# Three constant words behind each row of scores instead of memsets over found values, and the second norm's aggregation on GpSimd

### What does this kernel compute?

```python
q, k, v = heads(norm(x) @ wq.T + bq), heads(c @ wk.T + bk), heads(c @ wv.T + bv)
scores = einsum('bhqd,bhkd->bhqk', q, k) / sqrt(16)
vals, idx = top_k(where(mask, scores, neg), 64)        # of 77
probs = softmax(full(neg).at[idx].set(vals))
x = x + tanh(g_xattn) * (heads_back(probs @ v) @ wo.T + bo)
y = norm(x)                                            # second norm
for yt in y:                                           # 4 steps, over the batch index
    f, i = sigmoid(yt @ wf.T + c @ uf.T + bf), sigmoid(yt @ wi.T + c @ ui.T + bi)
    c = f * c + i * tanh(yt @ wc.T + c @ uc.T + bc)
out = x + tanh(g_ffn) * tanh(y @ wo2.T + c @ uo.T + bo2)
```

### What does the change do?

- Rows of `neg` grow from 77 to 80 words; the last three hold FILL (2^127), written once. The first MAX8 of each head reads all 80 and so finds the three and five scores; everything else reads the first 77. The two memsets of each slot go, with their waits.
- The first MAX8 is signalled in two parts (12 heads, 4 heads), and the replacements begin after the first part.
- `bn_aggr` of the second norm leaves VectorE, except for the last two tiles; GpSimd joins the two halves of the statistics with four operations more per tile.
- In the tail the output product of the last state uses the full f32 state and halved f32 weights (two products a half in place of six), so the split of the doubled state into a high and a low part is left out.
- The warm-up operand shares the memory of another tile.

```diff
-        neg = sb("neg", [P, 2, H, NK])
+        neg = sb("neg", [P, 2, H, NF])        # NF = NK + 16 - DROP = 80
...
+            def joined_deviation(t):
+                pool.wait_ge(ln2_stat, t + 1)
+                nc.gpsimd.tensor_tensor(apart2[:, 0:1], st2[:, 1:2], st2[:, 4:5], ALU.subtract)
+                nc.gpsimd.tensor_tensor(both2[:], st2[:, 1:3], st2[:, 4:6], ALU.add)
+                nc.gpsimd.tensor_scalar(apart2[:, 1:2], apart2[:, 0:1], apart2[:, 0:1], 0.25, ALU.mult, ALU.mult)
+                nc.gpsimd.tensor_scalar(ve2[:], both2[:, 1:2], 1.0 / D, apart2[:, 1:2], ALU.mult, ALU.add)
+                nc.gpsimd.tensor_scalar(ve2[:], ve2[:], EPS, None, ALU.add)
+                nc.gpsimd.tensor_tensor(rs2[:], ve2[:], minus_half[:], ALU.pow)
+                nc.gpsimd.tensor_scalar(nm2[:], both2[:, 0:1], rs2[:], -0.5, ALU.mult, ALU.mult)
...
-                    done = nc.vector.max(top[:, h], neg[:, u, h])
+                    done = nc.vector.max(top[:, h], neg[:, u, h, 0:NF if top is top1 else NK])
...
-                    largest(top1, u, range(H)).then_inc(top1_in, 1)
+                    largest(top1, u, range(FIRST_HEADS)).then_inc(top1_in, 1)
+                    largest(top1, u, range(FIRST_HEADS, H)).then_inc(top1_in, 1)
...
-                    hold(dve, held, top1_in, t + 1)
+                    dve.wait_ge(top1_in, 2 * t + 1)
...
-                if there(t - 2):
-                    hold(dve, held, ln2_stat, t - 1)
-                    nc.vector.bn_aggr(mv2[:], st2[:]).then_inc(ln2_var, 1)
...
-                    dve.wait_ge(top2_in, 2 * t + 1)
-                    nc.vector.memset(top2[:, 0:CUT, DROP - 8:8], -BIG).then_inc(top2_cut, 1)
...
-                    nc.vector.memset(top2[:, CUT:H, DROP - 8:8], -BIG).then_inc(top2_cut, 1)
...
-            finish(2, 0)
-            state_low(3)
...
-            last_high(3)
...
+            def out_last_state(dst):
+                pe.wait_ge(last_state_in, 2)
+                pe.wait_ge(half_w_in, 2)
+                c = (IB - 1) * 2 * P
+                for uu in range(2):
+                    last = products(dst[:, uu * D:(uu + 1) * D],
+                                    [(state[:, kk, c + uu * P:c + (uu + 1) * P], half_w[:, kk, :]) for kk in range(KD)],
+                                    start=False, skip_group_check=True)
+                return last
```

More of the change, by code:

```diff
@@ L55 @@
 BIG = 2.0 ** 126
+FILL = 2.0 ** 127
+NF = NK + 16 - DROP
 EPS = 1e-5
@@ L105 @@
 BEFORE_STATS = 4
-CUT = 12
 PART = (2, 2, 0, 1)
@@ L171, in build @@
         nm1, nm2 = sb("nm1", [P, T]), sb("nm2", [P, 1])
-        warm = sb("warm", [P, 4 * P], BF16)
+        both2, apart2 = sb("both2", [P, 2]), sb("apart2", [P, 2])
         st2, mv2, ve2, rs2 = sb("st2", [P, 6]), sb("mv2", [P, 2]), sb("ve2", [P, 1]), sb("rs2", [P, 1])
@@ L193, in build @@
         last_yTh, last_yTl = sb("last_yTh", [P, KD, 2, P], F32R), sb("last_yTl", [P, KD, 2, P], F32R)
+        warm = last_yTh[:].rearrange("p k u n -> p (k u n)").bitcast(BF16)[:, 0:4 * P]
         stage = hpre[:].rearrange("p i u d -> p (i u d)")
@@ L218, in build @@
         bo_high, bo_mid = spare[:, 0, 2 * D:5 * D // 2].bitcast(BF16), spare[:, 0, 5 * D // 2:3 * D].bitcast(BF16)
+        half_w = kept[:, 1].rearrange("p h n -> p (h n)")[:, 0:KD * D].rearrange("p (k d) -> p k d", k=KD)
         s_ps = ps("s_ps", [P, 3, 512])
@@ L247, in build @@
         score_ps, raw_in, neg_in = sem("score_ps"), sem("raw_in"), sem("neg_in")
-        min_in, top1_in, left_in, top2_in, top2_cut, kept_in = (
-            sem("min_in"), sem("top1_in"), sem("left_in"), sem("top2_in"), sem("top2_cut"), sem("kept_in"))
+        min_in, top1_in, left_in, top2_in, kept_in = (
+            sem("min_in"), sem("top1_in"), sem("left_in"), sem("top2_in"), sem("kept_in"))
         mag_in = sem("mag_in")
@@ L264, in build @@
         last_gate_ps, last_gate_done, out_in_ps = sem("last_gate_ps"), sem("last_gate_done"), sem("out_in_ps")
-        last_u_ps = sem("last_u_ps")
+        last_u_ps, half_w_in = sem("last_u_ps"), sem("half_w_in")
+        last_var = sem("last_var")
+        ln2_joined, ln2_apart, ln2_var_in = sem("ln2_joined"), sem("ln2_apart"), sem("ln2_var_in")
         last_old_part, last_input_part, last_state_in = (
@@ L358, in inverse_deviation @@
             def inverse_deviation(t, mv, ve, rs, nm, var_in, eps_in, rs_in, rstd, applied):
-                hold(pool, held, var_in, t + 1)
+                pool.wait_ge(var_in, t + 3 - T)
                 nc.gpsimd.tensor_scalar(ve[:], mv[:, 1:2], EPS, None, ALU.add).then_inc(eps_in, 1)
@@ L366, in inverse_deviation @@
                 nc.gpsimd.tensor_scalar(nm[:], mv[:, 0:1], rs[:], -1.0, ALU.mult, ALU.mult).then_inc(rstd, 1)
+            def joined_deviation(t):
+                pool.wait_ge(ln2_stat, t + 1)
+                nc.gpsimd.tensor_tensor(apart2[:, 0:1], st2[:, 1:2], st2[:, 4:5], ALU.subtract).then_inc(ln2_apart, 1)
+                nc.gpsimd.tensor_tensor(both2[:], st2[:, 1:3], st2[:, 4:6], ALU.add).then_inc(ln2_joined, 1)
+                pool.wait_ge(ln2_apart, 2 * t + 1)
+                nc.gpsimd.tensor_scalar(apart2[:, 1:2], apart2[:, 0:1], apart2[:, 0:1], 0.25, ALU.mult, ALU.mult
+                                        ).then_inc(ln2_apart, 1)
+                pool.wait_ge(ln2_joined, t + 1)
+                pool.wait_ge(ln2_apart, 2 * t + 2)
+                nc.gpsimd.tensor_scalar(ve2[:], both2[:, 1:2], 1.0 / D, apart2[:, 1:2], ALU.mult, ALU.add
+                                        ).then_inc(ln2_var_in, 1)
+                pool.wait_ge(ln2_var_in, t + 1)
+                nc.gpsimd.tensor_scalar(ve2[:], ve2[:], EPS, None, ALU.add).then_inc(ln2_eps, 1)
+                pool.wait_ge(ln2_eps, t + 1)
+                at_least(pool, yhat_in, t)
+                nc.gpsimd.tensor_tensor(rs2[:], ve2[:], minus_half[:], ALU.pow).then_inc(rs2_in, 1)
+                pool.wait_ge(rs2_in, t + 1)
+                nc.gpsimd.tensor_scalar(nm2[:], both2[:, 0:1], rs2[:], -0.5, ALU.mult, ALU.mult).then_inc(rstd2, 1)
             def weights_low(ns):
@@ L447, in from_least @@
                 at_least(pool, min_in, s)
-                nc.gpsimd.tensor_tensor(neg[:, v], neg[:, v],
+                nc.gpsimd.tensor_tensor(neg[:, v, :, 0:NK], neg[:, v, :, 0:NK],
                                         negmin[:, v].rearrange("p (h o) -> p h o", o=1)
@@ L482, in slot @@
                 if there(t - 2):
-                    inverse_deviation(t - 2, mv2, ve2, rs2, nm2, ln2_var, ln2_eps, rs2_in, rstd2, yhat_in)
+                    joined_deviation(t - 2)
                 if u == 0 and t + 8 in range(ON_ACT, T):
@@ L577, in deviation @@
             def deviation(t):
-                inverse_deviation(t, mv2, ve2, rs2, nm2, ln2_var, ln2_eps, rs2_in, rstd2, yhat_in)
+                inverse_deviation(t, mv2, ve2, rs2, nm2, last_var, ln2_eps, rs2_in, rstd2, yhat_in)
             pipeline(pool, slot, FIRST, IT - 1, BEGIN, END)
@@ L585, in _ @@
             residual(T - 3)
-            deviation(T - 3)
+            joined_deviation(T - 3)
             bias_rows()
@@ L600, in _ @@
             deviation(T - 1)
+            pool.wait_ge(kept_in, T)
+            nc.gpsimd.tensor_tensor(half_w, wfh[:, 7].bitcast(F32), wfl[:, 7].bitcast(F32), ALU.add).then_inc(half_w_in, 1)
+            pool.wait_ge(half_w_in, 1)
+            nc.gpsimd.tensor_scalar(half_w, half_w, 0.5, None, ALU.mult).then_inc(half_w_in, 1)
         @block.vector
@@ L641, in least @@
                 dve.wait_ge(raw0_in, n + 1)
-                nc.vector.tensor_reduce(negmin[:, 0, h0:h1], neg[:, 0, h0:h1], AX.X, ALU.min, negate=True
+                nc.vector.tensor_reduce(negmin[:, 0, h0:h1], neg[:, 0, h0:h1, 0:NK], AX.X, ALU.min, negate=True
                                         ).then_inc(min0_in, 1)
-            nc.vector.memset(warm[:], 0.0).then_inc(warm_set, 1)
+            nc.vector.memset(warm, 0.0).then_inc(warm_set, 1)
+            nc.vector.memset(neg[:, :, :, NK:NF], FILL)
             for s in range(2):
@@ L674, in take_out @@
                 for h in heads:
-                    done = nc.vector.match_replace(dst[:, u, h], top[:, h], neg[:, u, h], -BIG)
+                    done = nc.vector.match_replace(dst[:, u, h, 0:NK], top[:, h], neg[:, u, h, 0:NK], -BIG)
                 return done
@@ L683, in slot @@
                         done = largest(top1, 0, range(h0, h1))
-                    done.then_inc(top1_in, 1)
+                    done.then_inc(top1_in, 2)
                     set_up_values(0)
@@ L703, in slot @@
                     take_out(neg, top1, u, range(BEFORE_STATS, BEFORE_STATS + 3))
-                if there(t - 2):
-                    hold(dve, held, ln2_stat, t - 1)
-                    nc.vector.bn_aggr(mv2[:], st2[:]).then_inc(ln2_var, 1)
                 if there(t):
-                    take_out(neg, top1, u, range(BEFORE_STATS + 3, H)).then_inc(left_in, 1)
```

(42 more changed lines are left out.)

### Where does the old version spend its time?

One profiled execution on the slowest core, in us unless ns is written; L12 is line 12 of the kernel. 1 busy time (PEld: TensorE's weight loads), 2 busy tenths in 40 slices (PEclk: granted clock), 3 DMA queues, 4 the chain that ended last, 5 costly groups with the idle time before them and its releaser, 6 DMA issues.

```text
span 479.2 us, 12235 instructions
## 1 busy us (share of the span) xinstructions
PE 452.1 (94%) x3314; PEld 390.1 (81%) x3317; DVE 457.7 (96%) x3346; ACT 331.3 (69%) x751; POOL 325.6 (68%) x441
## 2 busy tenths in 40 slices
PE   8987769999999999999999999999999999989993
PEld 4545548898888898988988888889898888879992
DVE  4899999999999999999999999999999999996696
ACT  4578538787768778677877786886767676655653
POOL 5996746778676858586776778685867666768200
PEclk9979988999999999999999999999999999999999
DMA  8920000000000000000000000000000000000135
GB/s 280 312 88 0 2 1 2 2 1 2 1 3 1 2 1 3 1 2 2 3 1 2 1 1 2 2 1 1 3 2 1 1 2 2 1 1 2 47 111 197
DMA packets 12884, 13.07 MB, mean 27 GB/s; under 512 B 1168, under 2 KB 12688, under 8 KB 12816
## 3 DMA queue, kind: packets, MB, share of 16 engines
q1 hardware_dynamic: 12384, 12.25, 8.0%
q10 hardware_dynamic: 432, 0.05, 0.1%
HBM read 8.10 MB, written 4.19 MB: 26 GB/s over the span
## 4 chain that ended last, share of the span: by engine, by line
DVE 79%; PE 7%; POOL 5%; issue 3%; ACT 2%; DMA 1%; SPq 0%; DVEq 0%; POOLq 0%; ACTq 0%
DVE top L669 25%; DVE neg L675 20%; DVE kept L675 19%; DVE negmin L714 8%; DVE st L701 2%; PE g_ps L1329 2%; PE c_ps L1405 1%; DVE hpre L754 1%; PE s_ps L1329 1%; DVE xres L761 1%; DVE rden L726 1%; DMA xres<-x_dram 1%; POOL kbd L390 1%; POOL xres L437 1%; PE pt_ps L1291 1%
## 5 line engine op out<-in xcount | busy, mean ns | idle before, releaser
L669 DVE MAX8 top<-neg 128x8 f32<-128x77 f32 x1024 | 150.1, 224 | 0.0
L675 DVE MATCH_REPLACE8 neg<-top,neg 128x77 f32<-128x77 f32 x512 | 107.9, 223 | 0.0
L675 DVE MATCH_REPLACE8 kept<-top,neg 128x77 f32<-128x77 f32 x512 | 107.2, 225 | 0.1
L448 POOL TENSOR_TENSOR neg<-neg,negmin 128x1232 f32<-128x1232 f32 x31 | 69.7, 2250 | 33.1 <-DVE negmin L714 33.0
L1405 PE MATMUL c_ps<-vbd,probT 128*128 128x51 f32 (+2 forms) x640 | 75.1, 274 | 0.0
L1405 PEld LDWEIGHTS c_ps<-vbd,probT 128*128 128x128 f32 (+1 forms) x640 | 73.9, 192 | 0.4
L941 ACT ACTIVATE probT<-pt_ps,escale 128x512 f32<-128x512 f32 x64 | 44.0, 695 | 28.4 <-PE pt_ps L1291 28.4
L1443 PE MATMUL s_ps<-kbd,qT 64*128 64x154 f32 (+2 forms) x320 | 55.9, 403 | 0.0
L1291 PE MATMUL pt_ps<-ident,kept 128*128 128x128 f32 x320 | 47.3, 278 | 6.6 <-ACT kept L1012 3.7
L443 POOL TENSOR_TENSOR xres<-xres,attn 128x256 f32<-128x256 f32 x31 | 22.9, 737 | 43.5 <-ACT attn L1004 42.4
L1443 PEld LDWEIGHTS s_ps<-kbd,qT 64*128 64x128 f32 (+1 forms) x320 | 34.0, 194 | 19.9 <-issue 14.9
(11 more groups left out here) (250 smaller groups left out, 1186.9 us busy)
## 6 DMA issues: line engine op xcount, KB each, us to landing
xres<-x_dram SPq DMA_DIRECT2D x16, 256.0 KB, 4.6
out_dram<-xres SPq DMA_DIRECT2D x16, 256.0 KB, 2.2
hpre<-w_ffn_dram SPq DMA_DIRECT2D x1, 2048.0 KB, 11.8
hpre<-w_attn_dram SPq DMA_DIRECT2D x2, 256.0 KB, 4.3
brow<-brows_dram SPq DMA_DIRECT2D x1, 384.0 KB, 5.4
hpre<-ctxT_dram SPq DMA_DIRECT2D x1, 308.0 KB, 3.6
wa<-w_attn_dram SPq DMA_DIRECT2D x1, 256.0 KB, 4.7
wa<-w_attn_dram SPq DMA_DIRECT2D x8, 32.0 KB, 5.6
```

Source lines behind the costliest of these rows:

```text
L448: nc.gpsimd.tensor_tensor(neg[:, v], neg[:, v], negmin[:, v].rearrange("p (h o) -> p h o", o=1) .broadcast_to([P, H, NK]), ALU.add).then_i ...
L669: done = nc.vector.max(top[:, h], neg[:, u, h])
L675: done = nc.vector.match_replace(dst[:, u, h], top[:, h], neg[:, u, h], -BIG)
```

### What were the times without the change?

| | |
|---|---|
| time, median of 3 runs | 481.29 us (480.56 to 482.29) |
| the profiled execution's own time | 480.9 us |
| its span | 479.2 us |
| mean granted clock of TensorE | 0.984 |
| busy: TensorE, VectorE | 452.1 us (94%), 457.7 us (96%) |
| busy: ScalarE, GpSimd | 331.3 us (69%), 325.6 us (68%) |
| chain that ended last, by engine | VectorE 79%, TensorE 7%, GpSimd 5% |
| GpSimd's small operations of the second norm (L361, L366), mean | 227 ns, 264 ns |
| GpSimd's idle before the shift of `neg` (L448), x31 | 33.1 us |
| VectorE's idle before MAX8 (L669) and replacements (L675), as the profile lists it | 0.0 us and 1.1 us |

### What happened to the run time?

New time over old: 0.9954, so close to no change.

The changed kernel takes 479.08 us (median of 7 runs, 478.45 to 479.62) against 481.29 us before (480.56 to 482.29). The ratio is 0.9954, with a 95% interval of 0.9944 to 0.9964: faster by 0.46%, or 2.2 us, where 7.2 us were forecast. The time lies outside the stated range. Device times scatter by about a microsecond between executions; the profile is of the one that took 478.45 us.

The account below looks back on a forecast made before the run. The prediction took VectorE, 96% busy, to set the pace of the slots, with TensorE nearly full. From 481.3 us it took 6.6 us for slots and 1.1 us for the tail, added 0.5 us for TensorE: 474.1 us, range 470.8 to 477.8 us.

Parts of the forecast that it names:

- What leaves VectorE: VectorE's pipeline slots: split signal, aggregation and memsets, less three added words, save about 0.22 us a slot, 6.6 us over 30.
- What TensorE gives back: Pipeline turns: TensorE waits 0.5 us a turn for magnitudes, about VectorE's gain; half a microsecond off for turns it limits.
- The tail: After the last state: high part (0.64 us) and low part (0.70 us) leave, f32 products may run longer; 1.1 us saved.
- GpSimd, the way to a slower end: Pipeline: longer norm and later shift delay context's division and normed rows, about 0.7 us a turn, 484 us; slower: chance 0.05.

### Why was the prediction wrong?

**The main cause of the measured outcome.** The pipeline handles one tile of 128 rows a slot, and two slots make a turn. The change took 0.20 us out of each of VectorE's slots, but a turn has a second loop, TensorE's own work with its round trip through ScalarE, that takes 26.13 us. VectorE's turn was 26.29 us before and could be 25.90 us; it became 26.13 us, so 0.16 of 0.39 us came through. Leaving four of TensorE's matmuls out of each turn brought the changed kernel to 475.2 us, and did nothing to the kernel before (481.5 us beside 481.06 us). Changing only the order of two ScalarE operations, all work kept, brought the changed kernel to 475.1 us, ratio 0.9872 to the kernel before.

**What leaves VectorE: right.** The forecast summed the split signal, the aggregation, the two memsets and three more words in the first MAX8s to 0.22 us a slot. The slots that wait for nothing went from 13.15 to 12.95 us, so 0.20 us. The aggregation, forecast at 0.08 us, is 0.07 us: 13.01 us with it and 12.94 us without, both where VectorE sets the pace. With the second loop made shorter by ScalarE's order, the changed kernel took 475.1 us, 6.0 us under the kernel before on the same chip, where 7.2 us were forecast for the change: nearly all of the sum was there, behind a limit that the forecast took for half a microsecond.

**What TensorE gives back: the step that failed.** The forecast read the 0.5 us a turn in which TensorE waits for the magnitudes as room that VectorE's gain could use, and took only half a microsecond off the whole kernel's gain for it. It came from the list of waits of 100 to 420 us, 6.0 us in twelve turns, in which TensorE waits for ScalarE's magnitudes (the absolute values of `kept`, VectorE's result). The wait was not VectorE's. In the timeline of ScalarE of the kernel before, the copy of the projection waits 0.55 us for TensorE and the magnitudes follow it at once:

```profile
241.78 0.47 ACT L1004 ACTIVATE attn<-o_ps,tg 128x256 f32<-128x256 f32 x1 [0.55 <-PE o_ps L1426]
242.16 1.22 ACT L1012 ACTIVATE kept<-kept 128x1232 f32<-128x1232 f32 x1
```

while VectorE's last replacement into `kept` ended at 241.44 us, 0.7 us before ScalarE took it:

```profile
241.22 0.22 DVE L675 MATCH_REPLACE8 kept<-top,neg 128x77 f32<-128x77 f32 x1
```

TensorE waited for ScalarE, which waited for TensorE, and a shorter turn of VectorE shortens neither: the same wait is 5.9 us in the changed kernel, and 6.0 us in both kernels with four matmuls less a turn, whichever engine sets the pace. The row named the engine that came last, and the question of what that engine had waited for was not asked. The kernel before had also shown the loop's length: from about 98 to 268 us, where TensorE was still making up a late start, its magnitudes come back after 26.11 us (but for one turn of 26.4 us), and later, held by VectorE, after 26.30 us (timeline of ScalarE of the kernel before).

```profile
228.99 1.23 ACT L1012 ACTIVATE kept<-kept 128x1232 f32<-128x1232 f32 x1
...
255.10 1.23 ACT L1012 ACTIVATE kept<-kept 128x1232 f32<-128x1232 f32 x1
...
386.46 1.23 ACT L1012 ACTIVATE kept<-kept 128x1232 f32<-128x1232 f32 x1
...
412.76 1.22 ACT L1012 ACTIVATE kept<-kept 128x1232 f32<-128x1232 f32 x1
```

Sized from these rows, VectorE's turn of 26.29 us could fall to 26.11 us, at most 0.18 us in each of some 14 turns, 2.5 us, where the forecast kept 6.1 of 6.6 us.

The forecast called TensorE nearly full from its busy share of 94%, and that share could not say how near its limit was. It was 94% of the span when TensorE did not set the pace and 95% when it did; the share of its weight loads was 81% and 82%. The Trainium skill, "Perfetto Trace Analysis", section Identifying the Most-Contended Engine, says of TensorE that its matmul busy share is not a good measure of how close a kernel is to roofline. Here that share did not tell which engine set the pace either.

**The tail: right in mechanism, a little large in size.** The forecast was 1.1 us saved, by 0.64 us on ScalarE and 0.70 us on VectorE less somewhat longer products. The chain from the last state to the addition after its products is 0.83 us shorter by the traces. With the old tail alone put back the kernel took 479.31 us, which does not settle the size by itself. The two splits that left are 1.34 us, and the bias row of 0.39 us no longer follows the state either. Against that, the full f32 products took 1.74 us where the split ones took 1.44 us, and they began only at 466.36 us, behind TensorE's earlier products and the bias row, while the state had been ready since about 465.6 us. Four f32 matmuls of 256 columns (the trace lists them as eight pieces) in 1.74 us are 0.44 us each, against 0.12 us for one of the split kind. The Trainium skill, "FP8 and Floating Point Precision", section TensorE Precision Notes, has true FP32 as four passes through the array; the 3.6 times measured here is near that.

**GpSimd, the way to a slower end: it did not come about.** The slower end was that GpSimd's longer norm and later shift of `neg` would hold up the context and the normed rows for TensorE, to 484 us. Its norm grew by four operations, and its idle time before the shift fell from 33.1 to 5.0 us, but the changed kernel with four matmuls less a turn kept VectorE's 12.94 us a slot with all of GpSimd's work, and with the aggregation back on VectorE and the rest of the change in place the kernel took 478.35 us beside 479.08 us, a difference inside the intervals.

**How the parts meet the measured span.** The span fell by 2.6 us. The last state is computed 1.73 us earlier (464.95 for 466.68 us), and what follows it is 0.8 us shorter. Of the 1.73 us, about 0.8 us were there by the magnitudes at 84.4 us (85.2 us before). To about 268 us nothing was added, as TensorE's loop took 26.11 us before and 26.13 us after; by the magnitudes at 411.4 us (412.8 us before) the lead was 1.4 us, and the rest came in the last slots. VectorE's own last reduction, held to 26.29 us a turn before, starts 2.5 us earlier.

Part of this early lead stays open. Between 66 and 80 us the two executions ran at different granted clocks, 0.76 before and 0.88 after:

```profile
66.00:80.00 14.00, 12.10 (x71) 9.63 (x72) 13.95 (x109) 7.03 (x14) 6.98 (x9) 0.76 0.01 2
```

```profile
66.00:80.00 14.00, 11.57 (x78) 9.93 (x79) 14.00 (x110) 7.93 (x18) 7.67 (x14) 0.88 0.01 2
```

These are windows of the kernel before and of the changed kernel: length, busy time (and instructions) of TensorE, its weight loads, VectorE, ScalarE and GpSimd, then the clock, the share of DMA and GB/s. Worked out from the two means, that is about 6.7 and 3.4 us of the 14 us at 1.2 GHz, the rest at 2.4 GHz; from 62 to 66 us, ahead of the fall, TensorE had been busy for 2.07 and 2.06 of 4.00 us. No run here changed that clock alone, and how much of the lead it gave is not shown. Once TensorE sets the pace, what it is late by at the start is not made up. The seven executions of the changed kernel fit this but do not show it: three with a mean clock of 0.986 to 0.987 took 478.45 to 478.59 us, three at 0.974 to 0.978 took 479.08 to 479.18 us, and one at 0.983 took 479.62 us. The clock is not what keeps the changed kernel from the forecast: with ScalarE's order changed the same stretch ran at 0.76, and that kernel was the fastest of those that keep all the work.

### What carries over to other kernels?

Before counting a saving on the engine that sets the pace, find the length of the next loop: look for a stretch in which the second engine is catching up, and take its period there as the floor. An idle gap on that second engine is room only if what ends it goes back to the engine you speed up; follow the releaser one step further, and if it leads back to the waiting engine itself, the gap is part of its loop. Where an engine works in order, the order of two operations can be worth more than the work removed: here moving a copy behind the magnitudes made the change worth 6 us in place of 2.2 us. That the new order is worth nothing without the change was not tried.

### What did the runs show of the hardware?

The durations that the profile lists for VectorE's operations can differ between two profiles at the same pace. The kernel with ScalarE's order changed lists a mean of 334 ns for a MAX8, and the changed kernel 228 ns, yet the slots in which VectorE waits for nothing are 12.94 and 12.95 us.

```profile
L701 DVE MAX8 top<-neg 128x8 f32<-128x77 f32 (+1 forms) x1024 | 157.8, 334 | 0.0
```

So the cost of a small VectorE operation is to be read from distances between starts. By these the three added words and the split signal together changed the sixteen MAX8s' stretch from 2.36 to 2.29 us, and an aggregation listed at 0.17 to 0.20 us costs 0.07 us.
